# A fused attention, MLP and FP4 feed-forward layer: a new order of the work, a new plan of PSUM banks, and absolute values kept in PSUM

## The edit

The calls of all engines' lists stand in another order and the banks have other numbers. The waits for a bank's last reader leave the step functions; those that are not already implied stand in TensorE's list. The absolute values of a gated tile (`h_abs`) and its block maxima (`h_amax`) no longer have SBUF tiles: they are written to the bank of that tile's up product. The first group of x comes as two tiles, one on the queue of SyncE and one on that of ScalarE. The biases are loaded ahead of the attention weights. The head mask is built later on GpSimd and has its own semaphore. `load_silu` is called between two exponentials. The matmuls on ones before the first transposes are 24 instead of 20.

```diff
-WARM_UP = 20
+WARM_UP = 24
-GATE_BANK = (0, 5, 3, 1, 5, 3, 3, 4)
-UP_BANK = (2, 1, 0, 4, 6, 4, 1, 2)
-HT_BANK = (1, 0, 0, 5, 3, 0, 2)
-D_BANK = (7, 6, 1, 4, 5, 3, 2, 6)
+GATE_BANK = (5, 7, 4, 5, 5, 6, 6, 7)
+UP_BANK = (1, 6, 7, 1, 4, 0, 3, 6)
+HT_BANK = (2, 3, 1, 7, 4, 4, 3)
+D_BANK = (5, 2, 1, 7, 0, 5, 3, 2)
...
-        silu, h_y, h_abs = (per_tile(n, I) for n in ("silu", "h_y", "h_abs"))
+        silu, h_y = (per_tile(n, I) for n in ("silu", "h_y"))
-        h_amax, h_scale, h_inv = (per_tile(n, HB) for n in ("h_amax", "h_scale", "h_inv"))
+        h_scale, h_inv = (per_tile(n, HB) for n in ("h_scale", "h_inv"))
...
+        h_abs, h_amax = up_psum, [bank[b][:, I:I + HB] for b in UP_BANK]
...
-            for g in range(GROUPS):
+            load(x_in[0][:, 0, :], tile_of(x, 0), x_loaded[0])
+            for g in range(1, GROUPS):
                 load(x_in[g], group_of(x, g), x_loaded[g])
...
@@ GpSimd
             root1(0)
+            build_centring()
             root1(1)
             root1(2)
+            build_head_mask()
+            pads()
             root1(3)
...
@@ ScalarE
+            act.dma_start(out=x_in[0][:, 1, :], in_=tile_of(x, 1)).then_inc(x_loaded[0], 16)
+            act.dma_start(out=bias_f[:, 0:D], in_=bias_rows[:, :]).then_inc(bias_loaded, 16)
             act.dma_start(out=w_at[:, :], in_=w_attn[:, :]).then_inc(w_attn_loaded, 16)
-            act.dma_start(out=bias_f[:, 0:D], in_=bias_rows[:, :]).then_inc(bias_loaded, 16)
...
             copy_uT(0)
             exp_k(0)
+            copy_v(0)
+            exp_q(0)
             copy_uT(1)
-            copy_v(0)
+            copy_uT(2)
+            copy_wo()
+            exp_k(1)
             copy_v(1)
-            exp_q(0)
-            copy_uT(2)
-            exp_k(1)
-            abs_w(0)
+            load_silu()
             exp_q(1)
...
             relu(0, 0)
-            load_silu()
...
@@ TensorE
             turn_u(0)
             centre_wo()
-            stay_busy(2, 1)
             keys(0)
+            values(0)
+            queries(0)
             start_r(0)
-            queries(0)
             turn_u(1)
-            values(0)
+            keys_values(0)
             turn_u(2)
+            keys(1)
             values(1)
-            keys(1)
             queries(1)
+            queries(2)
+            pe.wait_ge(wo_ready, 1)
+            keys(2)
...
             gate(4)
-            up(4)
+            pe.wait_ge(h_neg_ready, 2)
             gate(5)
```

More of the change, by code:

```diff
@@ L34 @@
 EPS_FEATURE = (P * EPS_LN) ** 0.5
-WARM_UP = 20
[L39 to L52, removed]
-GATE_BANK = (0, 5, 3, 1, 5, 3, 3, 4)
-UP_BANK = (2, 1, 0, 4, 6, 4, 1, 2)
-HT_BANK = (1, 0, 0, 5, 3, 0, 2)
-LAST_HT_BANK = (7, 0, 7)
-D_BANK = (7, 6, 1, 4, 5, 3, 2, 6)
-HID_BANK = ((3, 1, 3, 0), (2, 1, 6, 7), (0, 1, 6, 0), (6, 3, 0, 4))
-ROW_COL_BANK = 2
+WARM_UP = 24
+UT_BANK = (0, 6, 0, 4)
+V_BANK = (3, 2, 2, 7)
+K_BANK = (2, 3, 1, 2)
+Q_BANK = (4, 6, 0, 1)
+KV_BANK = (7, 0)
+ATT_BANK = (3, 4, 4, 0)
+OT_BANK = (6, 7, 2, 2)
+R_BANK = (5, 3, 7, 2)
+N2T_BANK = (2, 3, 6, 6)
+S_BANK = (1, 3, 0, 5)
+T_BANK = (3, 5, 2, 2)
+VAR_BANK = (4, 4, 7, 7)
+W_BANK = (3, 4, 0)
+VT_BANK = (1, 3, 3, 3)
+GATE_BANK = (5, 7, 4, 5, 5, 6, 6, 7)
+UP_BANK = (1, 6, 7, 1, 4, 0, 3, 6)
+HT_BANK = (2, 3, 1, 7, 4, 4, 3)
+LAST_HT_BANK = (2, 4, 6)
+D_BANK = (5, 2, 1, 7, 0, 5, 3, 2)
+HID_BANK = ((6, 1, 5, 4), (0, 5, 0, 7), (4, 1, 7, 6), (2, 3, 0, 4))
+ROW_COL_BANK = 5
 WO_BANK = 1
-W2_BANK = 5
+W2_BANK = 6
 def bfloat16_parts(value):
@@ L413, in _ @@
             root1(0)
+            build_centring()
             root1(1)
             root1(2)
+            build_head_mask()
+            pads()
             root1(3)
+            centre_x(0)
+            scale_centring()
             w_scale_down(0)
-            scale_centring()
-            centre_x(0)
+            w_scale_down(1)
             centre_x(1)
-            w_scale_down(1)
             w_scale_down(2)
+            centre_x(2)
             root(0, 2)
-            w_scale_up_(0)
             root(1, 2)
[L426 to L429, removed]
+            centre_x(3)
             root(2, 2)
             root(0, 3)
-            centre_x(3)
+            w_scale_up_(0)
+            w_scale_up_(1)
             root(0, 4)
+            root(0, 5)
+            add_mean(0)
             root(3, 2)
-            root(0, 5)
             root(1, 3)
-            add_mean(0)
+            w_scale_up_(2)
+            root(2, 3)
             root(1, 4)
-            root(2, 3)
+            root(2, 4)
             root(1, 5)
-            root(2, 4)
+            root(2, 5)
+            h_scale_down(0)
             add_mean(1)
-            h_scale_down(0)
-            root(2, 5)
-            add_mean(2)
             h_scale_down(1)
             root(3, 3)
+            add_mean(2)
             h_scale_up(0)
@@ L452, in _ @@
             h_scale_down(2)
+            add_mean(3)
             h_scale_down(3)
-            add_mean(3)
             h_scale_down(4)
             root6(0)
+            h_scale_up(2)
+            root6(1)
+            h_scale_up(3)
             h_scale_down(5)
-            h_scale_up(2)
-            h_scale_up(3)
             h_scale_up(4)
-            root6(1)
             h_scale_down(6)
+            h_scale_down(7)
             h_scale_up(5)
-            h_scale_down(7)
             h_scale_up(6)
@@ L638, in _ @@
+            abs_w(0)
             abs_w(1)
+            copy_v(3)
             copy_oT(0)
-            abs_w(2)
-            copy_v(2)
             exp_k(3)
+            copy_oT(1)
             square2(0)
             exp_q(3)
-            copy_v(3)
+            square2(1)
             normalise2(0)
-            copy_oT(1)
+            abs_w(2)
+            affine2(0)
+            copy_w2()
+            normalise2(1)
             copy_row_col()
-            affine2(0)
-            square2(1)
+            relu(0, 1)
@@ L651, in _ @@
+            copy_oT(2)
             relu(0, 0)
-            load_silu()
[L653 to L658, removed]
             square2(2)
             relu(0, 3)
+            relu(0, 2)
+            affine2(1)
             normalise2(2)
             square3(0)
-            relu(1, 0)
             copy_s(0)
-            relu(1, 1)
+            relu(1, 2)
+            copy_oT(3)
             affine2(2)
-            relu(1, 2)
@@ L668, in _ @@
             relu(1, 3)
             square4(0)
+            relu(1, 0)
             relu(2, 0)
+            relu(1, 1)
+            relu(2, 1)
+            square5(0)
+            relu(2, 3)
             square2(3)
-            square5(0)
             square3(1)
+            relu(2, 2)
             copy_s(1)
-            relu(2, 1)
+            abs_v(0)
             normalise2(3)
-            relu(2, 2)
-            abs_v(0)
-            relu(2, 3)
+            square3(2)
+            copy_s(2)
@@ L680, in _ @@
+            copy_vT(0)
+            affine2(3)
             square4(1)
             copy_w(0)
[L682 to L685, removed]
             copy_w(1)
+            square4(2)
+            silu_gate(0)
             square5(1)
-            silu_gate(0)
-            square4(2)
             silu_gate(1)
+            square5(2)
             relu(3, 0)
             relu(3, 1)
-            square5(2)
             relu(3, 2)
+            relu(3, 3)
@@ L695, in _ @@
             abs_v(1)
             abs_h(0)
-            relu(3, 3)
             square3(3)
             copy_s(3)
+            abs_v(2)
             abs_h(1)
             copy_vT(1)
-            abs_v(2)
+            square4(3)
             silu_gate(2)
-            square4(3)
             silu_gate(3)
             copy_vT(2)
+            copy_w(2)
             square5(3)
             silu_gate(4)
+            copy_hT(0)
+            copy_hT(1)
             silu_gate(5)
-            copy_hT(0)
+            square6(0)
@@ L729, in _ @@
             square6(3)
+            square6(4)
             copy_hT(5)
-            square6(4)
             copy_hT(6)
+            square6(5)
             last_copy(0)
             last_copy(1)
-            square6(5)
+            last_copy(2)
             square6(6)
-            last_copy(2)
             square6(7)
@@ L1201, in _ @@
-            start_s(0)
+            values(2)
+            attend(0)
+            values(3)
+            attend(1)
+            queries(3)
+            turn_o(0)
+            pe.wait_ge(v_ready, 3)
+            keys(3)
+            start_r(1)
+            pe.wait_ge(v_ready, 4)
+            turn_o(1)
+            project(0)
+            keys_values(2)
+            project(1)
+            keys_values(3)
+            centre_w2()
+            attend(2)
+            turn_n2(0)
+            start_r(2)
@@ L1202, in _ @@
+            attend(3)
+            set_row_col()
             hidden(0, 1)
             turn_o(2)
-            attend(3)
-            start_r(2)
-            start_r(3)
+            hidden(0, 3)
+            pe.wait_ge(w2_ready, 1)
+            hidden(0, 0)
```

(214 more changed lines are left out.)

273 lines of the change are left out of this document (29 added, 244 removed).

## The computation

```python
def reference(x, ...):                       # x: 16 sequences x 512 x 128, fp32
    x = x + layernorm(attention_block(layernorm(x)))
    x = x + layernorm(ffn(layernorm(x)))
    return x

def attention_block(x, ...):                 # linear attention, 16 heads of 8
    Q, K, V = elu(x @ Wq + bq) + 1, elu(x @ Wk + bk) + 1, x @ Wv + bv
    KV, Ksum = einsum('nshd,nshm->nhmd', K, V), K.sum(axis=1)
    Z = 1 / (einsum('nlhd,nhd->nlh', Q, Ksum) + 1e-6)
    x = layer_norm(x + einsum('nlhd,nhmd,nlh->nlhm', Q, KV, Z) @ Wo + bo, g1, beta1)
    return layer_norm(x + relu(x @ W1 + b1) @ W2 + b2, g2, beta2)    # hidden width 512

def fp4(x):                                  # blocks of 16 along the last dimension
    scale = maximum(max(abs(block)) / 6, 1e-12)
    return nearest_of(0, .5, 1, 1.5, 2, 3, 4, 6)(abs(block / scale)) * sign(block) * scale

def ffn(x, w_gate, w_up, w_down):            # 128 -> 352 -> 128
    h = silu(fp4(x) @ fp4(w_gate).T) * (fp4(x) @ fp4(w_up).T)
    return fp4(h) @ fp4(w_down).T
```

## Where the time went without the edit

| what | before |
|---|---|
| median of 3 runs (lowest to highest) | 86.03 us (85.69 to 86.14) |
| the profiled execution's own time | 86.25 us |
| its span on the slowest core | 84.4 us |
| TensorE matmul busy | 71.1 us (84%) |
| VectorE busy | 58.9 us (70%) |
| ScalarE busy | 51.2 us (61%) |
| GpSimd busy | 52.8 us (63%) |
| TensorE busy from 10 to 50 us | 39.4 of 40 us |
| VectorE busy from 50 to 80 us | 29.5 of 30 us |
| mean granted TensorE clock, slowest core | 1.00 |
| spans of the 8 cores | 81.4 to 84.4 us |

### Profiler output for the unedited kernel

The page is one execution under the profiler, slowest core; times in us unless marked ns, Lnnn a source line. Parts: engine busy times, 40 slices in busy tenths (PEclk is TensorE's granted clock), DMA queues, the critical chain, the costliest instruction groups (busy, mean ns, idle before and its releaser), DMA issues.

```text
span 84.4 us, 1554 instructions; the slowest of 8 cores (81.4 to 84.4 us)
## 1 busy us (share of the span) xinstructions
PE 71.1 (84%) x426; PEld 57.3 (68%) x426; DVE 58.9 (70%) x194; ACT 51.2 (61%) x169; POOL 52.8 (63%) x103
## 2 busy tenths in 40 slices
PE   4965999989999999999999997898975983954930
PEld 2734989979989878998888774666734841853810
DVE  4079991768893400024675898999999999999840
ACT  0551215907977988977899775854738464137630
POOL 5664809870094593275793599577349957777750
PEclk9999999999999999999999999999999999999999
DMA  1898500000000000000000000000000000001041
GB/s 14 252 181 245 208 2 0 0 4 8 0 0 4 0 0 0 8 0 0 0 0 0 0 0 0 0 8 0 0 0 4 0 0 0 0 0 31 30 131 57
DMA packets 2335, 2.50 MB, mean 30 GB/s; under 512 B 396, under 2 KB 1944, under 8 KB 2328
## 3 DMA queue, kind: packets, MB, share of 16 engines
q1 hardware_dynamic: 2160, 2.15, 9.7%
q10 hardware_dynamic: 168, 0.27, 1.1%
HBM read 1.89 MB, written 0.52 MB: 29 GB/s over the span
## 4 chain that ended last, share of the span: by engine, by line
DVE 38%; PE 27%; ACT 11%; POOL 9%; issue 8%; DMA 4%; POOLq 1%; DVEq 0%
DVE silu L1519 7%; PE bank L757 6%; POOL rstd L366 6%; DVE h_y L1524 5%; DMA x_in<-in_x 4%; PE bank L743 4%; PE bank L952 3%; ACT junk L489 3%; DVE h_amax L1505 3%; DVE silu L1501 3%; DVE c L1444 3%; PE bank L862 2%; PE bank L973 2%; ACT hidT L547 2%; PE bank L751 2%
## 5 line engine op out<-in xcount | busy, mean ns | idle before, releaser
L366 POOL TENSOR_TENSOR rstd<-var_eps,minus_half 128x2 f32<-128x2 f32 x20 | 15.1, 755 | 16.6 <-ACT junk L489 11.3
L973 PE MATMUL bank<-hidT,w_centred 128*128 128x256 f32 x32 | 9.6, 385 | 0.6 <-ACT hidT L547 0.6
L952 PE MATMUL bank<-x1T,w_ff 128*128 128x256 f32 x32 | 9.7, 385 | 0.0
L1161 PE MATMUL bank<-ones 128*128 128x256 bf16 x40 | 7.8, 350 | 1.2 <-DVE ones L1542 1.2
L405 POOL TENSOR_TENSOR h_y<-silu,h_inv 128x352 f32<-128x352 f32 x8 | 6.7, 836 | 2.2 <-DVE h_inv L1515 2.0
L547 ACT ACTIVATE hidT<-bank,col 128x256 f32<-128x256 f32 x16 | 7.4, 472 | 1.0 <-PE bank L952 0.9
L1114 PE MATMUL bank<-wdT,hT 128*128 128x129 f32 (+1 forms) x48 | 6.8, 279 | 1.1 <-ACT wdT L588 1.0
L743 PE MATMUL bank<-ident,hq 128*128 128x128 f32 x24 | 4.4, 289 | 3.6 <-POOL hq L410 3.6
L410 POOL TENSOR_TENSOR hq<-h_y,h_scale 128x352 f32<-128x352 f32 x7 | 5.8, 827 | 2.3 <-DVE h_y L1524 2.3
L1114 PEld LDWEIGHTS bank<-wdT,hT 128*128 128x128 f32 (+1 forms) x48 | 6.0, 190 | 1.6 <-ACT wdT L588 1.3
L1161 PEld LDWEIGHTS bank<-ones 128*128 128x128 bf16 x40 | 4.9, 124 | 3.0 <-DVE ones L1542 1.2
(11 more groups left out here) (154 smaller groups left out, 198.7 us busy)
## 6 DMA issues: line engine op xcount, KB each, us to landing
w_rows<-in_w_fp SPq DMA_DIRECT2D x1, 560.0 KB, 7.2
x_in<-in_x SPq DMA_DIRECT2D x4, 128.0 KB, 4.1
w_ff<-in_w_ffn SPq DMA_DIRECT2D x1, 512.0 KB, 7.6
out_y<-y_out SPq DMA_DIRECT2D x8, 64.0 KB, 1.6
w_at<-in_w_attn ACTq DMA_DIRECT2D x1, 256.0 KB, 4.0
bias_f<-in_bias_rows ACTq DMA_DIRECT2D x1, 6.0 KB
col<-in_cols SPq DMA_DIRECT2D x1, 4.5 KB, 6.9
```

Of the source, the lines that this page charges most:

```text
L366: pool.tensor_tensor(of_group(rstd[n], g), of_group(var_eps[n], g), minus_half[:, :], ALU.pow).then_inc(rstd_ready[n], 1)
L952: nc.tensor.matmul(hid_psum[g][c], w_ff[:, c * P:(c + 1) * P], x1T[g], start=True, stop=True).then_inc(hid_done[c], 1)
L973: last = nc.tensor.matmul(s_psum[g], w2[:, c * D:(c + 1) * D], hidT[g][c][:, :, :], start=False, stop=c == HC - 1)
L1161: nc.tensor.matmul(bank[b][:, 0:GN], ones3[:, 0:P], ones3[:, :], start=True, stop=True)
```

## Expected

VectorE was taken to bound the kernel from about 50 to 80 us. The sum was 86.0 - 3.0 (PSUM placement) - 0.6 (table load 0.3, split x 0.3) = 82.4 us, range 80.2 to 84.8 us.

## Measured

The kernel now needs 4.9% less time.

| what | before | after |
|---|---|---|
| median (lowest to highest, 4 runs each) | 85.94 us (85.69 to 86.14) | 82.41 us (81.15 to 82.68) |
| ratio to before, 95% interval | | 0.9513 (0.9386 to 0.9641) |
| the profiled execution's own time | 86.25 us | 81.15 us |
| its span on the slowest core | 84.4 us | 79.3 us |
| spans of the 8 cores | 81.4 to 84.4 us | 77.7 to 79.3 us |

A forecast was written before the change was run, and what follows sets the result against it.

The forecast's parts named there:

- The two steps fall to 500 ns and VectorE saves 4.7 us: Quantising gated tiles, about 50 to 80 us: two VectorE steps fall from 828 and 762 to 500 ns, saving 4.7 us.
- A read of the maxima from PSUM costs 0.08 us for each tile, 0.6 us in all: Small reciprocal on each gated tile's block maxima: reading PSUM costs 0.08 us more per tile, leaving 4.1 of 4.7 us.
- 1.1 us are given back, since the banks are held longer and other engines come near, so the placement nets 3.0 us: Feed-forward: up banks held until quantisation ends and GpSimd, ScalarE, TensorE nearer the bound cost 1.1 of 4.1 us.
- The table load moves to a place where ScalarE is half idle and gains 0.3 us: Ahead of the feed-forward: the 1.28 us table load on the chain moves to where ScalarE is half idle, gaining 0.3 us.
- the strongest way to the other side: Table switched back and forth: two more 1.28 us loads on attention's chain, bank waits eat VectorE's gain; 87 us (slower: 0.08).
- The split of the first x gains 0.3 us: Kernel start: the first x, whose transfer ends at 4.6 us, comes in two halves on two queues, gaining 0.3 us.
- The rest of the order, which I gave nothing: TensorE, nearly full from 10 to 50 us with the same products: a new order can win only the holes; no gain counted.

## Looking back

### Why the prediction was right in its size, and which steps missed

Forecast: 82.4 us, between 80.2 and 84.8. Measured: 82.41 us.

**The main cause.** The kernel is faster because VectorE, which is full in the feed-forward, no longer waits for GpSimd in the two rounding steps of each gated tile. Their absolute values now come from PSUM, so each step has one input in SBUF instead of two. With the absolute values and the maxima put back into SBUF tiles, and all else as changed, the median was 85.47 us instead of 82.41, and from the first bias product of the attention to the end a core took 74.7 instead of 70.3 us: 4.4 us, more than the whole gain. About 0.5 us of it belongs to the maxima.

- *The two steps fall to 500 ns and VectorE saves 4.7 us:* right. They took 762 and 828 ns before and 511 and 500 ns after, which is 4.6 us. The reason, contention with GpSimd over SBUF, was right too: the same step took 1.12 us behind a GpSimd instruction and 0.51 us without that, and with the operand in PSUM it took 0.51 us even there.
- *A read of the maxima from PSUM costs 0.08 us for each tile, 0.6 us in all:* this step failed, with its sign. The small scale step took 234 ns before and 162 ns after, since in SBUF it too waited for GpSimd now and then (up to 0.55 us); with the maxima alone back in SBUF the kernel lost 0.5 us from the first bias product on. I had priced PSUM's access from another instruction with more elements, and had not asked whether a step with one input could wait.
- *1.1 us are given back, since the banks are held longer and other engines come near, so the placement nets 3.0 us:* too low. In the new order the placement was worth 4.4 us. The stretch from the last relu to the last rounding step did shrink from 26.3 us (core 6 before) to 23.5 us (core 0 after), 2.8 us, but that is a difference of two things: with both tiles back in SBUF and the new order kept it took 28.2 us. That the held banks cost something was not shown. What I can name of a loss is the scaling up of v, which still reads two SBUF tiles: it rose from 412 to 600 ns, 0.8 us in all, and the longest of the four took 1.01 us, 0.05 us behind the start of a GpSimd instruction.
- *The table load moves to a place where ScalarE is half idle and gains 0.3 us:* this step failed. It looked at where the load stands and not at which functions follow it. The silu load evicted the table of the exponentials, the exponentials then evicted silu's, and there were three loads where one was needed. The two among the exponentials left TensorE a hole (4.21 of 5 us busy from 15 to 20 us), but with one load behind the last exponential a hole of the same size stood from 20 to 25 us, and the two kernels were level there. What counted was the third: VectorE waited 1.29 us for the first silu behind it. With the load behind the last exponential that wait was gone, and from the first bias product to the end a core took 69.0 instead of 70.3 us, 1.3 us. I had named the switch back and forth as the strongest way to the other side, with its cost on the attention's chain; it happened, but its cost came at the first silu, and not the whole gain went.
- *The split of the first x gains 0.3 us:* about right in size on a typical core, where the new loads together were worth 0.5 us (78.0 against 78.5 us), while the medians of the time, 82.41 and 82.19 us, show nothing of it. It did not go as I thought: the first x comes sooner, but the attention weights then end the wait (8.6 us on the slowest core after).
- *The rest of the order, which I gave nothing:* the new order with both tiles in SBUF took 74.7 us where the old kernel took 73.8, and 1.3 us of that is the table. So the rest, the loads included, brought about 0.4 us (1.3 less 0.9), if the parts add up, which was not tried: the placement in PSUM was only taken away from the new order, not added to the old one.

The total thus came out at the forecast by luck, because misses cancelled: 1.6 us too good on the table (1.3 lost where 0.3 were to be won), against 1.4 us too bad on the placement in PSUM (4.4 instead of 3.0, most of it the maxima) and some tenths on the loads and the order. The main mechanism was right; that 82.41 us met 82.4 is not its merit.

### What to carry to other kernels

When VectorE is the full engine and GpSimd works beside it, look at the minimum, median and maximum of each VectorE instruction, not at its mean: a step that takes 0.51 us at some times and 0.9 to 1.1 us at others is a step to compare with GpSimd's timeline. Keeping one of two inputs in PSUM took that wait away on both sides, at the price of a bank held longer, and even a small step on 22 values gained. Ahead of moving a table load to an idle place, list the functions that follow it: a load between two uses of another table makes three loads out of one, and here the last of them was the dear one, since the full engine waited behind it.

### What the runs showed that I had not expected

- GpSimd loses in the same collisions. With both tiles in SBUF its scaling up took 965 ns on average and its small roots 680 ns, with PSUM 787 and 558 ns (core 0, from 50 us on). The groups of GpSimd by line in that stretch, with both tiles in SBUF:

```profile
L416 POOL TENSOR_TENSOR hq<-h_y,h_scale 128x352 f32<-128x352 f32 x7 | 6.8, 965 | 1.0 <-DVE h_scale L1339 0.5 <-DVE h_y L1353 0.5
...
L377 POOL TENSOR_TENSOR rstd<-var_eps,minus_half 128x1 f32<-128x1 f32 x8 | 5.4, 680 | 0.9 <-ACT junk L498 0.8
```

and in the kernel after:

```profile
L417 POOL TENSOR_TENSOR hq<-h_y,h_scale 128x352 f32<-128x352 f32 x7 | 5.5, 787 | 0.4 <-DVE h_y L1354 0.2 <-DVE h_scale L1340 0.2
L378 POOL TENSOR_TENSOR rstd<-var_eps,minus_half 128x1 f32<-128x1 f32 x8 | 4.4, 558 | 0.9 <-ACT junk L499 0.8
```

- What makes one of eight cores the slowest can lie in the first microseconds. On core 1 before, TensorE idled for 1.54 us ahead of the first transposes, and for 5 us its bf16 matmuls of 256 columns came 0.21 us apart, about twice the 0.11 us of the cores that ended at 81.4 us, though its granted clock was recorded as 1.00; it ended at 84.4 us. After, core 1 idled for 1.66 us while it waited for the weights and still had 0.11 us. So slow matmuls followed such a wait on some cores and not on others; what decides it stays open.
